# Loading x transposed as well, projecting the wide branch channel by channel, and a new order of work on all engines

## The chip, the cores and the metric

The kernel runs on one core of a Trainium2 chip, in one launch. The metric is device time in microseconds (us). The kernel before took 179.55 us, the median of two runs (178.99 and 180.11). The engines are TensorE (PE; its weight loads are PEld), VectorE (DVE), ScalarE (ACT), GpSimd (POOL) and SyncE (SP), which issues most of the transfers.

## The reference

One decoder layer over x of 1024 tokens by 128 features, all in float32. Three blocks, each added to x:

```
x = x + attn(layernorm(x))       # windows of 10 and 20 tokens, shifted by 5 and 10
x = x + xattn(ctx, layernorm(x)) # causal attention over the first 1024 rows of ctx; values = keys
x = x + moe(layernorm(x))        # a shared expert and 8 experts, top 2 of 8, 256 hidden units each

# in attn, with residual = its input:
xi = rmsnorm(x @ down_w + down_b, norm1_w)      # 64 wide, split into two branches of 32 channels
qkv = (xw @ qkv_w + qkv_b).reshape(..., 3, 8 heads, 4)
a = softmax(q k / 2 + rpb bias + shift mask);  o = a v;  o = o @ proj_w + proj_b
x = residual + concat(o1, o2) @ up_w + up_b
out = x + gelu(rmsnorm(x, norm2_w) @ ffn_w1 + b1) @ ffn_w2 + b2
```

"Narrow" below is the branch with windows of 10 tokens (b = 0), "wide" the one with windows of 20 (b = 1).

## The kernel before, in words

The 1024 tokens lie in 8 tiles of 128. Most stages run in two halves (h = 0, 1); the first stage cuts at tile 5 (`PARTS`), where the first half of the windows ends. Nothing loops at run time: each engine has an order of calls written out by hand (POOL L510 to L534, ACT L737 to L840, DVE L1130 to L1258, PE L1615 to L1772), and the engines meet through semaphores. An engine runs its list strictly in order, so a call that waits holds all calls behind it. Nearly all matmuls are issued by one helper (L1264), so views by line put them under that line, and they are told apart by the tiles they read.

**Front.** SP issues the loads in the order x part 0, x part 1, constants, ctx, bias, moe_w1, late, moe_w2, moe_b2 (L408 to L416). ACT issues `first` (down weights, centring matrix, identity) and the small weights. PE centres the down weights (`centre`), turns x tile by tile with 8 transposes (`x_columns`, L1284 to L1289), ACT copies the result (`xT_copy`), and PE multiplies it by the centred down weights (`xi_rows`). DVE takes the moments of x, POOL makes the reciprocal roots (`rstd`: a tensor_scalar, then a power), DVE scales, adds the bias, squares and sums (`xi_squares`) and normalises (`xi_norm`). PE turns the result into columns (`channels`), ACT or DVE copies these into `winT`.

**Windows.** `qkv_rows` projects: for each position i in a window and each group g of heads, one small matmul whose stationary operand is the set of window slots and whose moving operand are the 48 (narrow) or 24 (wide) columns of weights. That is 20 matmuls for a half of the narrow branch and 80 for a half of the wide one. Each float32 matmul stands in the trace as two records. ACT copies the result (`qkv_copy`). The wide tensor is [128, 12 channels, 20 positions, 2 heads]; a channel's 40 values lie side by side. DVE multiplies q and k for each of the 4 head channels (`window_product`), PE sums these products by matmuls with half an identity (`qk_sum`) and adds the bias table. DVE takes the maximum and subtracts it (`window_scores`), ACT exponentiates, DVE multiplies by v (`window_weighted`), PE sums (`value_sum`), DVE divides (`window_values`). In half 1 the four products are first added pairwise on DVE (`window_pairs`). In between PE makes the keys of the cross attention (`keys`, `scores_side`, `v_rows`).

**Middle and end.** Projection, feed-forward, cross attention tile by tile (`scores`, `row_max`, `softmax`, `p_columns`, `pT_copy`, `values`, `x2_tile`), then for each half the nine experts: `hidden` (six passes of 512 columns an expert), a gelu on ACT, `output` (16 records of 128 columns an expert) into one of two banks, and `moe_add` on DVE. `hidden` needs the weights split in a high and a low part: `w1_high` on ACT, `w1_low` in three cuts on POOL. After the last expert of a half SP stores each tile as its `moe_add` ends. POOL further makes xs (x plus the bias of the feed-forward; `xs_begin`, `xs_add`) and xn (the layernorm of x; `xn_tiles`).

## Time and profile before

| | |
|---|---|
| median of the two runs shown | 179.55 us |
| time of the profiled execution | 178.97 us |
| its span, first to last instruction | 177.1 us |
| PE busy | 161.9 us (91%), 1290 matmul records |
| DVE busy | 113.0 us (64%) |
| ACT busy | 86.1 us (49%) |
| POOL busy | 41.9 us (24%) |
| bytes moved | 5.41 MB, nearly all in the first 17 us |

The time has 1.87 us beside the span. The page's line of slices shows PE at nine tenths or more in most of the 40 slices (4.4 us each), DVE high in the first half and between three and six tenths in the second. A busy PE is not PE at its peak, since ends of matmuls are modelled and a record's duration overlaps the next one's.

### The profile page before, as it was taken

How to read it: one execution, taken by the hardware profiler on the slowest of the kernel's cores; microseconds unless marked ns; L12 is line 12 of the kernel's file. 1: busy time of each engine (PE TensorE's matmuls, PEld its weight loads, DVE VectorE, ACT ScalarE, POOL GpSimd, SP SyncE). 2: the span in 40 equal slices, each digit the busy share in tenths (PEclk: the TensorE clock that was granted, in tenths of full speed). 3: DMA queues.
4: the chain of work that ended last, by engine and by line, in shares of the span. 5: the costliest groups of instructions: out<-in, count | busy, mean ns of one | idle time of the engine just before them, and what ended most of it. 6: DMA issues, size and time to landing. Idle time of an engine off the chain costs nothing.

```text
span 177.1 us, 3364 instructions
## 1 busy us (share of the span) xinstructions
PE 161.9 (91%) x1290; PEld 132.4 (75%) x1290; DVE 113.0 (64%) x277; ACT 86.1 (49%) x156; POOL 41.9 (24%) x59
## 2 busy tenths in 40 slices
PE   0899999999989588999799999999999999999991
PEld 0774785879976234988458877879999989879990
DVE  6564599797697988884966359535337736613442
ACT  2333161533263257075765558777942259462330
POOL 2576049995000700020750200110011000000000
PEclk9999999996999858999999999999999999999999
DMA  6996000000000000000000000000000002000002
GB/s 177 279 332 269 4 6 0 4 4 0 0 2 0 0 0 4 0 0 0 0 6 2 0 0 4 0 0 0 4 0 0 0 6 59 2 0 4 0 0 59
DMA packets 2588, 5.41 MB, mean 31 GB/s; under 512 B 321, under 2 KB 1835, under 8 KB 2316
## 3 DMA queue, kind: packets, MB, share of 16 engines
q1 hardware_dynamic: 2256, 4.91, 8.7%
q10 hardware_dynamic: 316, 0.29, 0.5%
q8 instruction: 10, 0.16, 0.4%
q14 instruction: 6, 0.05, 0.1%
HBM read 4.67 MB, written 0.52 MB: 29 GB/s over the span
## 4 chain that ended last, share of the span: by engine, by line
PE 83%; DVE 7%; ACT 3%; issue 2%; DMA 2%; POOL 0%; DVEq 0%
PE ps L1264 76%; DMA first_sb<-in_first 2%; DVE prod L920 2%; PE ps L1523 2%; PE ps L1315 1%; ACT ox L631 1%; DVE prod L930 1%; PE ps L1288 1%; PE ps L1457 1%; PE ps L1451 1%; DVE xcT L989 1%; DVE stat L968 1%; DVE vn L972 1%; DVE xl L1061 1%; PE ps L1413 1%
## 5 line engine op out<-in xcount | busy, mean ns | idle before, releaser
L732 ACT ACTIVATE hid<-ps,consts_sb 128x512 f32<-128x512 f32 x36 | 24.1, 687 | 27.2 <-PE ps L1264 26.9
L1264 PEld LDWEIGHTS ps<-moe_w_sb,hid 128*128 128x128 f32 x288 | 34.2, 192 | 1.1
L1264 PE MATMUL ps<-moe_w_sb,hid 128*128 128x128 f32 x288 | 34.6, 275 | 0.0
L1126 DVE SCALAR_TENSOR_TENSOR acc<-ps,wts,acc 128x128 f32<-128x128 f32 x64 | 18.0, 343 | 13.1 <-PE ps L1264 13.1
L920 DVE TENSOR_TENSOR prod<-qkv 128x800 f32<-128x800 f32 (+1 forms) x16 | 14.8, 967 | 4.0 <-ACT qkv L585 2.3
L444 POOL TENSOR_SCALAR rstd<-mv 128x1 f32<-128x1 f32 (+3 forms) x12 | 2.4, 196 | 60.9 <-DVE mv L1055 34.9
L1264 PE MATMUL ps<-prod,half_ident 128*128 128x400 f32 x36 | 14.7, 532 | 2.0 <-DVE prod L930 2.0
L1264 PE MATMUL ps<-xf_hi,w_hi 128*128 128x512 f32 x36 | 16.2, 451 | 0.0
L1264 PE MATMUL ps<-xf_lo,w_hi 128*128 128x512 f32 x36 | 14.2, 394 | 0.0
L1264 PE MATMUL ps<-xf_hi,w_lo 128*128 128x512 f32 x36 | 14.1, 392 | 0.0
L1264 PE MATMUL ps<-prod,first_sb 128*128 128x200 f32 x70 | 13.8, 361 | 0.0
L446 POOL TENSOR_TENSOR rstd<-rstd,minus_half 128x1 f32<-128x1 f32 (+3 forms) x16 | 13.2, 825 | 1.3
L952 DVE TENSOR_TENSOR prod<-prod,qkv 128x800 f32<-128x800 f32 (+1 forms) x16 | 11.9, 807 | 2.3 <-ACT prod L618 2.3
L1264 PEld LDWEIGHTS ps<-prod,first_sb 128*128 128x128 f32 x70 | 13.3, 210 | 0.1
L1264 PEld LDWEIGHTS ps<-prod,half_ident 128*128 128x128 f32 x36 | 6.5, 196 | 5.8 <-issue 2.9
L462 POOL TENSOR_SCALAR xn<-x_sb,mv,rstd 128x128 f32<-128x128 f32 x8 | 10.7, 1348 | 0.0
L1264 PE MATMUL ps<-v_sb,prT 128*128 128x128 f32 x72 | 9.6, 278 | 0.0
L1264 PE MATMUL ps<-gT,x1T 128*128 128x512 f32 (+3 forms) x24 | 9.5, 497 | 0.0
L1264 PEld LDWEIGHTS ps<-v_sb,prT 128*128 128x128 f32 x72 | 8.8, 191 | 0.9 <-issue 0.7
L631 ACT ACTIVATE ox<-vn 32x160 f32<-32x160 f32 (+1 forms) x12 | 4.0, 334 | 11.1 <-DVE vn L972 10.8
L1264 PEld LDWEIGHTS ps<-xf_lo,w_hi 128*128 128x128 f32 x36 | 6.8, 188 | 1.6
L498 POOL TENSOR_TENSOR xs<-xs,xp 128x512 f32<-128x512 f32 x2 | 2.8, 1400 | 21.5 <-DVE xp L996 21.5
(157 smaller groups left out, 285.6 us busy)
## 6 DMA issues: line engine op xcount, KB each, us to landing
moe_w_sb<-in_moe_w SPq DMA_DIRECT2D x2, 1152.0 KB, 11.3
pr<-in_ctx SPq DMA_DIRECT2D x1, 576.0 KB, 7.7
out<-acc SPq DMA_DIRECT2D x8, 64.0 KB, 1.6
late_sb<-in_late SPq DMA_DIRECT2D x1, 404.0 KB, 11.9
ffn_hids<-in_bias SPq DMA_DIRECT2D x1, 369.7 KB
x_sb<-in_x SPq DMA_DIRECT2D x1, 320.0 KB, 3.5
x_sb<-in_x SPq DMA_DIRECT2D x1, 192.0 KB, 3.9
first_sb<-in_first ACTq DMA_DIRECT2D x1, 160.0 KB, 3.6
```

Source lines behind the costliest of these rows:

```text
L444: step(pool.tensor_scalar(dst, src, scale, eps, ALU.mult, ALU.add))
L446: pool.tensor_tensor(dst, dst, minus_half[:, 0:dst.shape[1]], ALU.pow).then_inc(ready, 1)
L462: pool.tensor_scalar(xn[:, t, :], x_sb[:, t, :], mv[:, t, 0:1], rstd0[:, t:t + 1], ALU.subtract, ALU.mult).then_inc(xn_ready, 1)
L498: pool.tensor_tensor(xs[:, hs, :], xs[:, hs, :], xp[h][:], ALU.add).then_inc(xs_ready, 1)
L631: act.activation(ox[b][r, 0:w, g * n:(g + 1) * n], vn[b][r].rearrange("p (i c) -> p i c", c=n), ACT.Copy).then_inc(ox_ready[b], 1)
L732: act.activation(hid[:, k % DEEP, c, :], ps[:, c, :], ACT.Gelu, bias=cols_sb[:, i:i + 1]).then_inc(moe_h_ready, 1)
L920: product = dve.tensor_tensor(prod[b][:, d, :].rearrange(SHAPE, i=w, h=nh), spread(q, 1, w), spread(k, 2, w), ALU.mult)
L930: dve.tensor_tensor(prod[b][:, 0:2, :], prod[b][:, 0:2, :], prod[b][:, 2:4, :], ALU.add).then_inc(qk_ready[b], 1)
L952: dve.tensor_tensor(prod[b][:, d, :].rearrange(SHAPE, i=w, h=nh), sc[b].rearrange(SHAPE, i=w, h=nh), spread(v, 2, w), ALU.mult).then_inc(w ...
L1126: dve.scalar_tensor_tensor(acc[:, g, :], ps[:, slot_bank(n), t * D:(t + 1) * D], wts[h][:, t, e:e + 1], acc[:, g, :], ALU.mult, ALU.add).t ...
L1264: return pe.matmul(dst, lhs, rhs, start=start, stop=stop)
L1523: last = pe.transpose(ps[:, pT_bank(t, n), (k - a) * P:(k - a + 1) * P], pr[:, t % 2, key_at(t, k):key_at(t, k) + P], ident)
```

## The change

- **Loads.** A second copy of x, transposed by the host (`xT`, 128 features by 1024 tokens, 512 KB), is loaded in the same two parts, each right behind its part of x, the constants after the first pair. `x_columns` and `xT_copy` are gone; `xi_rows` waits for its part of the load, and part 0 goes to bank 1, part 1 to bank 3.
- **Wide projection.** `qkv_columns(h, a)` is one matmul for 10 positions: stationary are 128 columns of weights (four groups of 24 channels, each padded to 32), moving are 320 columns (10 positions by 32 slots). Channels come out on the partitions. DVE turns them in blocks of 32 by 32 (`window_turn`, one instruction for each of the four, PSUM to SBUF), which gives [slot, position, 32 channels]. 4 matmuls stand in the place of 160. A channel's 2 heads then lie together, with a step of 32 values from position to position. The wide `qkv_copy` calls are gone.
- **First norm.** DVE writes x*x/64 beside a column of 1e-6 and sums 65 columns, so POOL's `rstd1_pow` is the power alone.
- **POOL.** `xs_begin` moves behind both `rstd1_pow`; the three `w1_low` cuts are spread out and wait for `qk_sum` results (cuts 0 and 1 for the first wide and narrow sum, cut 2 for the second wide sum); `xs_add` waits for the second narrow sum; the order of `rstd2_pow`, `rstd3_pow` and `rstd4_pow` calls changes.
- **Last output.** The last expert of half 1 writes its four tiles to banks 4 to 7, and PE signals tile by tile (`last_ps`), where before it signalled once after all four.
- **Order.** All four lists are new. The front of each is below. `keys` and `scores_side` move behind the first sums, the second half's cross attention is pulled ahead of much of the experts' work, and `output` calls stand one `hidden` later.

```diff
@@ sync
             for n, part in enumerate(PARTS):
+                cols = slice(part.start * P, part.stop * P)
                 sp.dma_start(x_sb[:, part, :], x[:, part, :]).then_inc(ld_x[n], 16)
-            sp.dma_start(consts_sb[:], consts).then_inc(ld_vec, 16)
+                sp.dma_start(xT_sb[:, cols], xT[:, cols]).then_inc(ld_xT[n], 16)
+                if n == 0:
+                    sp.dma_start(consts_sb[:], consts).then_inc(ld_vec, 16)
@@ gpsimd
             def rstd1_pow(n):
                 pool.wait_ge(ss_ready, n + 1)
-                rstd(rstd1[:, PARTS[n]], ss[:, PARTS[n]], 1.0 / DI, 1e-6, rstd1_ready)
+                part = PARTS[n]
+                pool.tensor_tensor(rstd1[:, part], ss[:, part], minus_half[:, part], ALU.pow).then_inc(rstd1_ready, 1)
             def w1_low(a):
                 pool.wait_ge(w1_high_ready, 1)
+                if a < 2:
+                    pool.wait_ge(qk_ps[1 - a], 1)
+                else:
+                    pool.wait_ge(qk_ps[1], 2)
             def xs_add(h):
                 pool.wait_ge(xp_ready, h + 1)
+                pool.wait_ge(qk_ps[0], 2)
...
             rstd0_pow(0)
-            xs_begin()
             rstd0_pow(1)
             rstd1_pow(0)
             rstd1_pow(1)
+            xs_begin()
+            w1_low(0)
             clear()
-            w1_low(0)
-            w1_low(1)
             narrow()
             xn_tiles()
-            w1_low(2)
+            rstd2_pow(0)
             xs_add(0)
-            rstd2_pow(0)
+            w1_low(1)
             rstd3_pow(0)
+            rstd2_pow(1)
             xs_add(1)
-            rstd2_pow(1)
             rstd4_pow(0)
             rstd4_pow(1)
+            rstd3_pow(1)
             rstd4_pow(2)
+            w1_low(2)
             rstd4_pow(3)
-            rstd3_pow(1)
@@ scalar, the order of its front
             half_copy()
             downc_copy()
-            xT_copy(0)
-            xT_copy(1)
+            window_cols(0, 0)
+            window_cols(1, 1)
+            bias_split()
             wqc_copy()
-            bias_split()
-            k_copy()
-            window_cols(0, 0)
-            qkv_copy(1, 0)
             window_cols(0, 1)
             w1_high()
-            qkv_copy(0, 0)
-            window_cols(1, 1)
+            qkv_copy(0)
             window_exp(1, 0)
             pu_copy()
+            k_copy()
             g_copy()
-            qkv_copy(0, 1)
             window_exp(0, 0)
@@ vector
+            def window_turn(h, a):
+                dve.wait_ge(qkv_ps[1], 2 * h + a + 1)
+                i = slice(10 * a, 10 * a + 10)
+                dve.transpose(qkv20[h][:, i, :].rearrange("p i c -> p (i c)"),
+                              ps[:, 4 * h + a, 0:320]).then_inc(qkv_ready[1], 1)
...
             xi_squares(0)
+            xi_norm(0)
             xi_squares(1)
-            xi_norm(0)
             window_cols20()
-            bias_low()
             xi_norm(1)
+            window_turn(0, 0)
+            window_turn(0, 1)
             window_product(1, 0, 0)
             window_product(1, 0, 1)
+            bias_low()
             window_product(1, 0, 2)
             window_product(1, 0, 3)
             window_product(0, 0, 0)
+            window_turn(1, 0)
+            window_turn(1, 1)
...
+            xp_norm(0)
             window_scores(1, 1)
-            xp_norm(0)
             window_scores(0, 1)
@@ tensor
+            def qkv_columns(h, a):
+                br = BRANCHES[1]
+                qkv_waits(1, h)
+                cols = winT[1][:, h * XCOLS:h * XCOLS + br["slots"] * br["w"]]
+                cols = cols.rearrange("p (s i) -> p i s", i=br["w"])
+                mm(ps[:, 4 * h + a, 0:320].rearrange("p (i s) -> p i s", s=br["slots"]), qkvw_sb[:, QKV:QKV + P],
+                   cols[:, 10 * a:10 * a + 10, :]).then_inc(qkv_ps[1], 1)
...
             centre()
-            x_columns(0)
-            x_columns(1)
             xi_rows(0)
-            query_centre()
             xi_rows(1)
-            keys(0)
-            keys(1)
             channels(1, 0)
             channels(0, 0)
-            scores_side(0)
-            qkv_rows(1, 0)
-            scores_side(1)
+            query_centre()
+            qkv_columns(0, 0)
+            channels(1, 1)
             channels(0, 1)
-            qkv_rows(0, 0)
+            qkv_columns(0, 1)
+            qkv_columns(1, 0)
+            qkv_columns(1, 1)
+            qkv_rows(0)
             qk_sum(1, 0, 0)
             qk_sum(1, 0, 1)
             qk_sum(1, 0, 2)
-            channels(1, 1)
             qk_sum(1, 0, 3)
+            keys(0)
+            keys(1)
+            proj_up()
+            qkv_rows(1)
             qk_sum(0, 0, 0)
             qk_sum(0, 0, 1)
-            proj_up()
-            qkv_rows(1, 1, 0, 10)
-            qkv_rows(1, 1, 10)
             qk_sum(0, 0, 2)
             qk_sum(0, 0, 3)
+            scores_side(0)
+            scores_side(1)
+            value_sum(1, 0)
             v_rows()
-            qkv_rows(0, 1)
-            value_sum(1, 0)
             value_sum(0, 0)
@@ output of an expert
+                elif (h, e) == LAST:
+                    pe.wait_ge(x2_ready, NT)
...
                 for t in range(TH):
                     for c in range(NC):
-                        last = mm(ps[:, slot_bank(n), t * D:(t + 1) * D], hid[:, k % DEEP, c, t * P:(t + 1) * P],
+                        last = mm(output_cols(h, e, t), hid[:, k % DEEP, c, t * P:(t + 1) * P],
                                   moe_w2_sb[:, e, c, :], start=(c == 0), stop=(c == NC - 1))
-                last.then_inc(moe_ps, 1)
+                    if (h, e) == LAST:
+                        last.then_inc(last_ps, 1)
+                    elif t == TH - 1:
+                        last.then_inc(moe_ps, 1)
```

## Rows read from the trace of the kernel before

**Rows 1.** Busy time by stretch: stretch, length, then each engine's busy us, PEclk, DMA

```profile
24.33:40.61 16.28, 16.28 (x247) 11.79 (x245) 14.57 (x14) 5.55 (x14) 15.86 (x13) 0.99 0.01 2
40.61:49.20 8.59, 8.58 (x42) 8.27 (x40) 6.04 (x10) 2.82 (x8) 1.70 (x1) 0.82 0.00 0
...
58.00:60.00 2.00, 0.06 (x1) 0.09 (x1) 2.00 (x2) 0.65 (x5) 1.83 (x3) 1.00 0.00 0
60.00:69.00 9.00, 7.37 (x13) 2.98 (x14) 8.11 (x10) 4.33 (x6) 0.97 (x1) 0.62 0.00 0
...
76.00:95.15 19.15, 17.02 (x111) 13.01 (x111) 12.81 (x48) 13.29 (x36) 7.11 (x13) 1.00 0.00 1
95.15:173.33 78.18, 78.16 (x545) 69.02 (x543) 40.11 (x131) 43.53 (x65) 4.16 (x10) 1.00 0.02 5
```

**Rows 2.** PE in the timeline: start, duration of the run of records, what

```profile
4.91 1.92 PE L1288 MATMUL ps<-first_sb,x_sb 128*128 128x128 f32 x8
...
7.51 2.39 PE L1264 MATMUL ps<-downc,acc 128*128 128x64 f32 x10 [0.69 <-ACT acc L563]
...
11.67 3.73 PE L1264 MATMUL ps<-pr 128*128 128x512 f32 x4
...
15.19 1.89 PE L1315 MATMUL ps<-first_sb,xi 128*32 128x128 f32 x10
...
16.92 1.02 PE L1264 MATMUL ps<-kT,pr 128*128 128x512 f32 x2
17.87 2.69 PE L1264 MATMUL ps<-qkvw_sb,prT 33*32 33x24 f32 x160
...
33.07 2.67 PE L1264 MATMUL ps<-qkvw_sb,prT 33*32 33x24 f32 x160
...
38.12 2.56 PE L1264 MATMUL ps<-qkvw_sb,hid 33*64 33x48 f32 x40
```

**Rows 3.** DVE and POOL in the timeline, the front's chain

```profile
10.00 0.49 DVE L879 TENSOR_TENSOR xi<-ps,rstd 128x320 f32<-128x320 f32 x1 [3.10 <-issue]
...
12.45 1.31 POOL L446 TENSOR_TENSOR rstd<-rstd,minus_half 128x5 f32<-128x5 f32 x1
...
16.57 0.76 DVE L900 TENSOR_SCALAR prT<-ps,consts_sb 32x530 f32<-32x530 f32 x1 [2.21 <-PE ps L1315]
...
21.22 3.70 DVE L920 TENSOR_TENSOR prod<-qkv 128x800 f32<-128x800 f32 x4 [2.07 <-ACT qkv L585]
```

**Rows 4.** DVE in the timeline, single operations beside POOL and alone

```profile
25.16 1.86 DVE L920 TENSOR_TENSOR prod<-qkv 128x400 f32<-128x400 f32 x1 [0.24 <-ACT qkv L585]
26.94 2.17 DVE L920 TENSOR_TENSOR prod<-qkv 128x400 f32<-128x400 f32 x1
...
55.67 0.56 DVE L920 TENSOR_TENSOR prod<-qkv 128x400 f32<-128x400 f32 x1
...
57.86 1.94 DVE L930 TENSOR_TENSOR prod<-prod 128x800 f32<-128x800 f32 x1
```

**Rows 5.** POOL in the timeline, beside them

```profile
24.75 3.93 POOL L474 TENSOR_TENSOR w_lo<-moe_w_sb,w_hi 128x768 fp32r<-128x768 f32 x2 [8.61 <-ACT w_hi L599]
...
57.42 1.53 POOL L498 TENSOR_TENSOR xs<-xs,xp 128x512 f32<-128x512 f32 x1 [15.11 <-DVE xp L996]
```

**Rows 6.** Groups by line and shape: count, busy us, mean ns, idle before

```profile
L989 DVE TENSOR_TENSOR xcT<-ps,xcT 128x156 f32<-128x156 f32 x2 | 0.8, 430 | 0.6 <-ACT xcT L651 0.6
...
L989 DVE TENSOR_TENSOR xcT<-ps,xcT 128x104 f32<-128x104 f32 x2 | 0.6, 337 | 0.0
```

**Rows 7.** The end in the timeline

```profile
173.42 1.12 DVE L1126 SCALAR_TENSOR_TENSOR acc<-ps,wts,acc 128x128 f32<-128x128 f32 x4 [0.66 <-PE ps L1264]
...
175.12 0.43 SPq L422 DMA_DIRECT2D out<-acc  x1
```

**Rows 8.** The page's DMA issues: KB each, us to landing

```profile
pr<-in_ctx SPq DMA_DIRECT2D x1, 576.0 KB, 7.7
```

**Rows 9.** Value sums of 200 columns at the full clock, PE in the timeline

```profile
70.88 5.24 PE L1264 MATMUL ps<-prod,first_sb 128*128 128x200 f32 x30
```

More of the change, by code:

```diff
@@ L84, in spread, with decoder_layer @@
     return ap.broadcast_to(shape)
-def decoder_layer(nc, x, ctx, first, consts, proj_up, up_w, qkv_w, bias, late, moe_w1, moe_w2,
+def decoder_layer(nc, x, xT, ctx, first, consts, proj_up, up_w, qkv_w, bias, late, moe_w1, moe_w2,
                   moe_b2, out):
@@ L884, in xi_squares @@
                 settle()
-                step(dve.tensor_tensor(xi2[:, part, :], xi[:, part, :], xi[:, part, :], ALU.mult))
+                step(dve.scalar_tensor_tensor(xi_sq[:, part, 0:DI], xi[:, part, :], 1.0 / DI, xi[:, part, :],
+                                              ALU.mult, ALU.mult))
                 settle()
-                dve.tensor_reduce(ss[:, part], xi2[:, part, :], AX.X, ALU.add).then_inc(ss_ready, 1)
+                dve.tensor_reduce(ss[:, part], xi_sq[:, part, :], AX.X, ALU.add).then_inc(ss_ready, 1)
             def xi_norm(n):
@@ L1282, in query_centre @@
                 mm(ps[:, 7, DI:DI + P], wqT_sb, down_sb[:, DI:DI + P]).then_inc(wqc_ps, 1)
[L1284 to L1289 removed]
             def xi_rows(n):
[L1292 removed]
+                pe.wait_ge(ld_xT[n], 16)
                 pe.wait_ge(downc_ready, 1)
@@ L1661, in _ @@
             value_sum(0, 1)
-            x1_columns(0)
             out_columns(1, 1)
-            scores(0)
-            scores(1)
             out_columns(0, 1)
             out_project(1, 1)
+            out_project(0, 1)
+            x1_columns(0)
+            scores(0)
+            to_tokens(1)
+            scores(1)
+            scores(2)
             p_columns(0, 0)
-            out_project(0, 1)
             p_columns(1, 0)
-            scores(2)
+            scores(3)
+            h_columns(1)
@@ L1672, in _ @@
             values(0)
-            to_tokens(1)
-            scores(3)
+            ffn_hidden(1, 0)
             p_columns(2, 0)
+            ffn_hidden(1, 1)
             values(1)
+            ffn_output(1)
+            xf_columns(0)
+            values(2)
+            x1_columns(1)
             p_columns(3, 0)
-            values(2)
-            h_columns(1)
+            scores(4, 0)
+            scores(4, 1)
+            scores(5, 0)
             values(3)
-            ffn_hidden(1, 0)
-            xf_columns(0)
+            p_columns(4, 0)
@@ L1683, in _ @@
             xf_columns(1)
-            ffn_hidden(1, 1)
             xf_columns(2)
+            scores(5, 1)
+            p_columns(4, 1)
+            values(4)
             xf_columns(3)
-            ffn_output(1)
+            scores(6, 0)
+            p_columns(5, 0)
             hidden(0, 0, 0)
+            scores(6, 1)
+            p_columns(5, 1)
             hidden(0, 0, 1)
-            x1_columns(1)
             router_logits(0)
             hidden(0, 1, 0)
-            scores(4, 0)
-            scores(4, 1)
@@ L1695, in _ @@
             hidden(0, 1, 1)
+            output(0, 0)
+            values(5)
+            scores(7, 0)
             hidden(0, 2, 0)
-            output(0, 0)
-            scores(5, 0)
-            p_columns(4, 0)
-            scores(5, 1)
+            p_columns(6, 0)
             hidden(0, 2, 1)
-            p_columns(4, 1)
+            hidden(0, 3, 0)
+            p_columns(6, 1)
+            scores(7, 1)
+            hidden(0, 3, 1)
             output(0, 1)
-            scores(6, 0)
-            p_columns(5, 0)
@@ L1706, in _ @@
-            scores(6, 1)
-            values(4)
-            hidden(0, 3, 0)
-            hidden(0, 3, 1)
-            p_columns(5, 1)
+            values(6)
+            hidden(0, 4, 0)
             output(0, 2)
+            p_columns(7, 0)
+            hidden(0, 4, 1)
             weight_rows(0)
-            hidden(0, 4, 0)
-            values(5)
+            hidden(0, 5, 0)
+            hidden(0, 5, 1)
+            p_columns(7, 1)
             expert_bias(0)
-            scores(7, 0)
-            scores(7, 1)
@@ L1718, in _ @@
-            p_columns(6, 0)
-            hidden(0, 4, 1)
-            hidden(0, 5, 0)
-            p_columns(6, 1)
-            hidden(0, 5, 1)
             output(0, 3)
+            output(0, 4)
             hidden(0, 6, 0)
-            output(0, 4)
             hidden(0, 6, 1)
-            p_columns(7, 0)
-            values(6)
-            p_columns(7, 1)
+            values(7)
             hidden(0, 7, 0)
+            output(0, 5)
+            hidden(0, 7, 1)
+            hidden(0, 8, 0)
             xf_columns(4)
-            hidden(0, 7, 1)
@@ L1733, in _ @@
-            values(7)
-            hidden(0, 8, 0)
-            output(0, 5)
-            hidden(0, 8, 1)
-            output(0, 6)
             xf_columns(5)
             xf_columns(6)
+            output(0, 6)
             xf_columns(7)
+            hidden(0, 8, 1)
             output(0, 7)
-            output(0, 8)
             hidden(1, 0, 0)
```

270 lines of the change are left out of this document (144 added, 126 removed).

## The prediction

> **What bounds the kernel now.** I read the busy time by stretch first [rows 1]. From 95.15 to 173.33 us PE is busy 78.16 of 78.18 us at the full clock, with DVE and ACT at about half: this stretch is PE's, and nothing that only helps another engine shortens it. From 76 to 95.15 PE is busy 17.02 of 19.15 us, so 2.1 us are waits. From 49 to 76 the bound is DVE: it is busy 8.11 of the 9 us from 60 on, and all of the 2 us before, in which PE stands (0.06 us busy). From 24.33 to 49.2 PE is the bound again (16.28 of 16.28, 8.58 of 8.59). The front up to 24.33 is a relay over all engines, and much of PE's work there runs at half pace: two 512-column matmuls (four records) took 3.73 us at 11.67, one took 1.02 us at 16.92 [rows 2]. The granted clock falls twice more, to a mean of 0.82 over 40.61 to 49.20 and 0.62 over 60 to 69 [rows 1]; its two levels are 2.4 and 1.2 GHz, and the means mix them.
>
> So three things can pay: PE work that is removed, the front's relay, and the last stores. The profiled execution had a span of 177.1 us and a time of 178.97, 1.87 more; it lies 0.58 us under the median of 179.55. The sum is made on the span.
>
> **The front, to the first wide product sum (now 24.33).** The eight transposes (1.92 us) and the two copies behind them go [rows 2]. The weights are centred and copied by about 5.4 us. The transposed part 0 is 320 KB more in front; the load of ctx, 576 KB, lands 7.7 us after its issue behind everything else [rows 8], so I put the added 512 KB at about 1.8 us for ctx and those behind it, which nobody in the new order needs before 14 us, and at none for part 0, issued second. `xi_rows(0)` then starts at 5.5 instead of 7.51 and takes 2.39, to 7.9 [rows 2]. DVE's four operations of 0.49 us take 2.1 with their gaps (10.00 to 12.1 now), to 10.0 [rows 3]. POOL's power is 1.31 us [rows 3]; the operation ahead of it, 0.3 us with its gap, is gone, and so is the queueing behind `xs_begin`: 11.4. From the end of that power (13.76) to the start of the wide window copy (16.57) it is 2.8 us now, then 0.76 for the copy [rows 3]: 15.0 in the new kernel against 17.33, a gain of 2.3.
>
> Then PE: four wide matmuls of 320 columns. By the 512-column rows one is 0.64 us at full pace and 1.17 at half [rows 2]. They stand for 160 + 160 records of 2.69 and 2.67 us. Six transposes at 0.19 (1.1), and the narrow half 0, 2.56 us at full pace [rows 2], by twice that at most at half, more likely 3.6, since such small matmuls are not all streaming. With 0.4 for hand-overs that makes 21.6 at full pace, 24.8 at half. I take 22.6, nearer to full pace, because before the pace had doubled by 16.9. **Gain 1.7**, ends -0.5 and 2.7.
>
> DVE's turns are not in the trace. The nearest row is the PSUM operation of 320 columns, 0.49 us [rows 3]; below by no more than a fifth, above by two. I take 0.49, the same size from the same memory. The first two stand where ACT's copy stood (0.57 in the trace, one on the path), so nothing; the other two, 1.0 us, fall where DVE would wait for the sums on PE. If that cover were gone they cost 1.0.
>
> **From there to the last value sum (49.20).** PE gains the keys (2 x 1.02) and their second product (2 x 1.02), 4.1 us at full pace, and loses the wide half 1 (2.67) and three transposes (0.5). **Loss 1.0.** ACT now makes the second key copy ahead of the narrow exponential; the value sum of the wide branch and v's transposes cover that wait, about 2 us. The slow clock cost 8.58 minus 7.0 us, for 40 records of 200 columns where 30 took 5.24 [rows 1, 9]. It came right behind the 40 narrow records and eight transposes, which the new order parts. I take three quarters of 1.6: **gain 1.2**, ends 0 and 1.6.
>
> **Middle, 49 to 76.** `window_pairs` of the narrow branch took 1.94 us beside POOL's `xs_add` of 1.53 [rows 4, 5]; by its 800 elements it should be 0.99. The new wait keeps the two apart: 0.95 back. Against it, `w1_low(1)` moves here. Two of these cuts ran over 3.93 us, and DVE's two products beside them took 1.86 and 2.17 where one alone is 0.56 [rows 4, 5]: 2.9 us for two, 1.45 for one. There it was hidden behind PE; here it falls on the weighting, which is the path. The `xs_add` calls wait behind the same sums, beside operations that read PSUM. Some 0.5 comes from PE's wait at 58 [rows 1]. **Zero**, ends -1.5 and 2. `xp_norm` ahead of `window_scores` costs 0.67 us to one and gives it to the other.
>
> **76 to 95.** The second half's attention now fills in; of 2.1 us of waits I take **1.2**, ends 0 and 2.1. `w1_low(2)`, 2.0 us of POOL, stands ahead of `rstd4_pow(3)` and all of the first `hidden` waits for it; scores of the second half cover it. If they do not, it costs up to 2.0. From 95 on, nothing to gain: **zero**, ends -2 and 0.
>
> **The end.** PE is done at 173.33; four adds take 1.12 from 173.42, and the last store is issued at 175.12 [rows 7]. With a signal for each tile only the last add (0.35 us, 0.1 of hand-over) follows PE: the issue comes 0.45 us after PE, not 1.8. **Gain 1.3**, ends 0.9 and 1.4.
>
> Sum: 1.7 - 1.0 + 1.2 + 0 + 1.2 + 0 + 1.3 = 4.4 us. Span 172.7, time **174.6**, 2.8% under the median. A measurement of this kernel can tell 2% from no change, which lies at 175.96 and 183.14.
>
> **A rule against the change.** The moving operand of the new matmuls steps 20 values from column to column; that of the 512-column rows steps one. No row shows it; twice the plain row bounds it above (0.64 more each, 2.6 us in all), nothing below, and I take 0. The Trainium skill, SBUF — State Buffer, in the section on the DMA port swizzle, says that an SBUF line is 16 bytes and wants at least two hits for full bandwidth; this operand hits each line once, so by the rule the sum would be nearer to 2 than to 4.4. No run here shows it yet.
>
> **The rivals.**
> - *The clock* (0.20). Before 24 us the new PE has a wait of 2.7 us (9.2 to 11.9) and no 512-column work, which before stood from 11.67 to 15.4, just ahead of the doubling of the pace [rows 2]. If half pace lasts into the wide product sums, the front is at its lower end (-2.2 against my value) and half of the 6.2 us of sums take 1.5 us longer: 174.6 + 3.7 = 178.3. For it: those rows. Against: PE is busy throughout from 15 on. The Trainium skill (TensorE: Matmul & The Clock Gate, What's actually happening) says that the throttled state is the default and that activity releases it; that points the same way.
> - *All waits go* (0.14). Neither fall of the clock returns: 0.4 more at 49, 1.4 in the middle, 0.9 from 76 to 95, and 0.4 in the front: 171.5.
> - *Expert stretch gives it back* (0.09). The second half's cross attention makes PE wait for ACT's switches between exponential and gelu; PE has no slack there [rows 1]. 2 us there and 1.2 not gained: 177.8.
> - *Slower* (0.08). The wide q, k and v are now read in pairs that stand 32 values apart. The strided adds take 430 and 337 ns for 156 and 104 elements [rows 6], 1.8 ns an element against about 1.0 for the wide products (3.70 us for four of 800 [rows 3]). If the eight wide products and eight weightings run so, each costs 0.6 more, 9.6 us, nearly all on DVE's path: 184.2. It decides from about 0.5 us an operation. Against it: pairs fill half a line, those adds step by single values.
> - That the change does not do what it says is small: fewer matmuls and no transposes are plain in the code.
>
> **Numbers.** The forecast's case has 0.49, of which 0.06 lies above 175.96. Faster: 0.43 + 0.14 = 0.57. Slower: 0.08, and 0.01 from the clock. Same: the rest, 0.34. The range leaves out the slower case and the tails: 171.0 to 179.2; the forecast's own is 172.6 to 176.6.
>
> **What would show it.** The first L1264 record on `prod` and `half_ident` at 21.6 to 23, not 24.33. A turn at 0.49. Wide products at 0.93. Narrow pairs at 1.0. The first 200-column sum at 39 to 40. PE's last record near 170.2, and the last store issued 0.45 behind it. I am wrong if PEclk is 0.5 in new places before 40, if wide products take 1.4, or if PE shows waits behind 95.

## The result, and the profile after

The changed kernel takes **188.52 us** in the median (187.33 to 189.92, 11 runs) beside 179.76 (176.01 to 183.11, 10 runs) of the kernel before: ratio **1.062**, 95% interval 1.054 to 1.070. I had said 174.6, and no higher than 179.2. It is slower, for which I had given 9 in 100. One and the same kernel varies by some us with the granted clock, so the last part of the experiments compares executions of equal clock. The profiled execution has a span of 185.6 us and a time of 187.4. From the busy time of its page:

```profile
PE 160.8 (87%) x970; PEld 128.7 (69%) x970; DVE 117.5 (63%) x282; ACT 83.2 (45%) x152; POOL 40.1 (22%) x57
```

Where the 8.5 us of span went, by the start of the same step in both (the later kernel's time second): first wide product sum 24.33, 25.40; the first half's last window values 49.34, 52.02; the second half's 77.10, 79.29; last PE record's end 173.33, 182.37. So 1.1 us are lost in the front, 1.6 up to the end of the first half, 0.5 come back in the middle, **6.9 are lost behind 79 us**, and 0.5 comes back at the end.

**The front.** PE and DVE in the timeline of the changed kernel: start, duration, engine, line, operation; in brackets the idle time ahead and who ended it. The last row is of the busy time by stretch (columns as under "Behind 60 us").

```profile
14.98 1.67 PE L1306 MATMUL ps<-prT,qkvw_sb 33*128 33x320 f32 x2
17.22 1.46 PE L1353 MATMUL ps<-first_sb,xi 128*32 128x128 f32 x6 [0.57 <-DVE xi L920]
18.61 4.34 PE L1306 MATMUL ps<-prT,qkvw_sb 33*128 33x320 f32 x6
22.88 2.58 PE L1306 MATMUL ps<-qkvw_sb,hid 33*64 33x48 f32 x40
25.40 2.96 PE L1306 MATMUL ps<-prod,half_ident 128*128 128x400 f32 x4
...
13.67 0.76 DVE L927 TENSOR_SCALAR prT<-ps,consts_sb 32x530 f32<-32x530 f32 x1
...
17.09 0.50 DVE L939 STREAM_TRANSPOSE qkv<-ps 128x320 f32<-128x320 f32 x1
...
20.87 1.89 DVE L954 TENSOR_TENSOR prod<-qkv 128x800 f32<-128x800 f32 x2
...
24.00:26.00 2.00, 2.00 (x27) 1.80 (x25) 1.97 (x3) 0.48 (x1) 0.00 (x0) 1.00 0.00 0
```

The window copy is done at 14.43, three us earlier than in [rows 3]. From there PE needs 11 us to the first sum. Each channels-first matmul is two records; the four take 1.67 + 4.34 = 6.0 us, against 5.36 for the 320 small records that they replace [rows 2]. The granted clock in the profile's rows is no help here: it reads 1.00 from the start to 38 us, yet the 400-column records at 25.40 take 0.74 us each, where those of the kernel before at 24.33 take 0.40, and a transpose takes 0.24 (1.46 for six), where keys_gate below has 0.14. In the kernel before it also reads 1.00 at 11.67, where the records took twice the later time [rows 2]. Before the first change of level that the profile records, half pace is seen in durations only. Below, "half pace" means such durations, and a granted clock of 0.50 one that the profile gives.

**Behind 60 us.** Busy time by stretch: length, then busy us and instructions of PE, PEld, DVE, ACT, POOL, then the granted clock.

```profile
60.00:76.00 16.00, 10.98 (x43) 7.34 (x42) 14.59 (x18) 7.21 (x15) 4.27 (x4) 0.89 0.00 1
...
79.29:110.26 30.97, 23.62 (x146) 17.60 (x146) 21.27 (x65) 17.54 (x43) 9.63 (x16) 1.00 0.01 2
...
110.26:182.37 72.11, 72.11 (x510) 64.75 (x508) 36.02 (x118) 39.00 (x58) 2.99 (x8) 1.00 0.02 5
```

From the second half's last window values to the first expert's `hidden` PE waits 7.35 us here. The same stretch of the kernel before:

```profile
77.10:95.18 18.08, 16.21 (x107) 12.44 (x106) 11.75 (x42) 12.26 (x33) 7.11 (x13) 1.00 0.00 1
```

There it waits 1.87. The first `hidden` is 15.1 us later (95.18 to 110.26); 6 us of that are PE work that now stands ahead of it (72.11 behind it, not 78.15), the rest is the 9 us by which PE ends later. Of the 6.9 us lost, 5.5 are thus waits of PE; the other 1.4 are busy time of PE beyond the 6.0 that moved, and were not traced. What is late first is the first half's own attention: ACT's copy of its transposed x (`x1T_copy(0)`), and with it the scores and softmax that used to fill PE's waits. The copy before, and after:

```profile
76.81 0.60 ACT L673 ACTIVATE x1T<-ps 128x512 f32<-128x512 f32 x1
...
84.68 0.60 ACT L699 ACTIVATE x1T<-ps 128x512 f32<-128x512 f32 x1 [0.30 <-PE ps L1527]
```

That copy is 7.9 us late, the first `hidden` 15.1. The chain that ended last runs in between through the second half: its feed-forward norm on DVE (89.87), its feed-forward on PE (93.11 to 98.3), `x1T_copy(1)` (99.80), `row_max` and softmax (101.89 to 105.5). The feed-forward stood ahead of the first `hidden` before, too; `x1T_copy(1)` and what follows it are new there.

**Holds between POOL and DVE.** Four operations of DVE in the changed kernel, each with POOL's beside it:

```profile
14.73 2.44 DVE L920 TENSOR_TENSOR xi<-xi,rstd 128x192 f32<-128x192 f32 x1 [0.31 <-POOL rstd L492]
...
14.60 2.35 POOL L480 TENSOR_TENSOR xs<-x_sb,consts_sb 128x1024 f32<-128x1024 f32 x1
...
66.39 3.38 DVE L986 TENSOR_TENSOR prod<-prod,qkv 128x800 f32<-128x800 f32 x2
...
66.21 1.81 POOL L503 TENSOR_TENSOR w_lo<-moe_w_sb,w_hi 128x768 fp32r<-128x768 f32 x1
...
89.87 1.75 DVE L1036 TENSOR_TENSOR sq<-xp,rstd 128x512 f32<-128x512 f32 x1 [0.87 <-POOL rstd L469]
...
89.81 1.27 POOL L528 TENSOR_TENSOR xs<-xs,xp 128x512 f32<-128x512 f32 x1
...
102.75 1.71 DVE L1059 TENSOR_TENSOR nmx<-nmx,rstd 128x1 f32<-128x1 f32 x1
...
102.63 1.81 POOL L503 TENSOR_TENSOR w_lo<-moe_w_sb,w_hi 128x768 fp32r<-128x768 f32 x1
```

Alone they take 0.36, 1.9, 0.66 and 0.16 us. In no pair does DVE's operation end before POOL's. After the last one PE waits 1.86 us for a softmax (bracket of its record at 105.52). Together they are some 6 us of DVE time. Two of them, at 89.87 and 102.75, lie on the chain above. My first theory was that these holds are the loss; the rivals were the middle's order and the front.

### The profile page after: what moved, and what is told of

The parts are those of the page before. It is cut to its first block, busy times and chain, and to the rows that moved or that the text cites. A ratio compares the mean times of both kernels' runs of the same rounds, so it can differ in the third digit from the quotient of the medians.

```text
span 185.6 us, 2733 instructions
## 1 busy us (share of the span) xinstructions
PE 160.8 (87%) x970; PEld 128.7 (69%) x970; DVE 117.5 (63%) x282; ACT 83.2 (45%) x152; POOL 40.1 (22%) x57
## 4 chain that ended last, share of the span: by engine, by line
PE 49%; DVE 11%; ACT 3%; issue 1%; POOL 1%; DVEq 0%; POOLq 0%
PE ps L1306 45%; DVE prod L986 3%; PE ps L1573 2%; DVE sq L1036 1%; DVE prod L993 1%; DVE acc L1163 1%; DVE nmx L1059 1%; DVE prod L976 1%; DVE stat L974 1%; ACT x1T L699 1%; ACT sq L684 1%; PE ps L1527 1%; ACT ox L657 1%; POOL rstd L469 1%; ACT pr L708 1%
## 5 line engine op out<-in xcount | busy, mean ns | idle before, releaser
L1306 PE MATMUL ps<-prod,half_ident 128*128 128x400 f32 x36 | 16.6, 596 | 1.0 <-DVE prod L964 1.0
L986 DVE TENSOR_TENSOR prod<-prod,qkv 128x800 f32<-128x800 f32 (+1 forms) x16 | 13.4, 896 | 2.5 <-ACT prod L644 2.5
L1306 PE MATMUL ps<-xf_lo,w_hi 128*128 128x512 f32 x36 | 14.2, 393 | 0.0
L1306 PE MATMUL ps<-prod,first_sb 128*128 128x200 f32 x70 | 12.4, 334 | 1.2 <-DVE prod L993 1.2
L1306 PEld LDWEIGHTS ps<-prod,first_sb 128*128 128x128 f32 x70 | 11.8, 190 | 2.0 <-DVE prod L993 1.5
L954 DVE TENSOR_TENSOR prod<-qkv 128x800 f32<-128x800 f32 (+1 forms) x16 | 11.9, 772 | 0.1
L1306 PEld LDWEIGHTS ps<-prod,half_ident 128*128 128x128 f32 x36 | 7.6, 226 | 6.1 <-issue 3.9
L469 POOL TENSOR_TENSOR rstd<-rstd,minus_half 128x1 f32<-128x1 f32 (+3 forms) x14 | 10.6, 754 | 1.2
L708 ACT ACTIVATE pr<-ps,nmx,rstd 128x128 f32<-128x128 f32 (+7 forms) x8 | 6.6, 824 | 5.2 <-DVE nmx L1059 5.2
L503 POOL TENSOR_TENSOR w_lo<-moe_w_sb,w_hi 128x768 fp32r<-128x768 f32 x3 | 5.4, 1812 | 16.0 <-PE ps L1306 16.0
L1573 PE MATMUL ps<-first_sb,pr 128*128 128x128 f32 x36 | 6.0, 276 | 3.1 <-ACT pr L708 2.9
```

The costliest lines, as they stand in the source:

```text
L469: pool.tensor_tensor(dst, dst, minus_half[:, 0:dst.shape[1]], ALU.pow).then_inc(ready, 1)
L503: pool.tensor_tensor(w1_lo[:, e], moe_w1_sb[:, e], w1_hi[:, e].bitcast(F32), ALU.subtract).then_inc(w1_low_ready, 1)
L708: act.activation(pr[:, t % 2, 0:n], score_cols(t), ACT.Exp, bias=nmx[:, t:t + 1], scale=rstd3[h][:, t % TH:t % TH + 1], accum_out=den[:, t ...
L954: product = dve.tensor_tensor(prod[b][:, d, :].rearrange(SHAPE, i=w, h=nh), spread(q, 1, w), spread(k, 2, w), ALU.mult)
L986: dve.tensor_tensor(prod[b][:, d, :].rearrange(SHAPE, i=w, h=nh), sc[b].rearrange(SHAPE, i=w, h=nh), spread(v, 2, w), ALU.mult).then_inc(w ...
L1306: return pe.matmul(dst, lhs, rhs, start=start, stop=stop)
```

## The experiments

The lists of the four engines were recombined: "old" means in the order of the kernel before. Times are medians; a ratio is to the kernel before on the same chip.

**pool_old.** The changed kernel with POOL's list and waits of before:

```diff
-xs_begin after rstd1_pow(1); w1_low(1) after xs_add(0); w1_low(2) after rstd4_pow(2)
+xs_begin after rstd0_pow(0); w1_low(0), (1) before narrow(); w1_low(2) before xs_add(0)
-pool.wait_ge(qk_ps[...], ...)   # in w1_low and xs_add
```

> The changed kernel with POOL's list and waits as before (only the root for the second half's layernorm keeps its place ahead of the third small root, which the new order needs). Collision theory: POOL's moved two-tensor operations hold DVE up in four places of the changed trace, 2.0 us at the second norm, 1.4 at the weighting, 1.1 at the second feed-forward norm, 1.6 at a [128x1] maximum; without them 183 to 185 us. Order theory: those holds are covered, the loss is the new order of the middle on PE, ACT and DVE; 187 to 188.5 us. Clock theory (half pace before 28 us): 187 to 188.5 us.

188.33 us, 1.070 (1.063 to 1.076): nothing won. `xi_norm(1)` is back at 0.36 us, but three wide products at 23.86 now take 5.68 beside `w1_low`, and the narrow pairs 1.94. The holds moved rather than went. So POOL's new list is not what loses; what the holds would give back if they went altogether, this run does not show.

**rest_old.** The changed kernel with PE's order of before behind `value_sum(0, 0)`, ACT's behind `ot_copy(0, 0)`, DVE's behind `window_pairs(0, 1)`:

```diff
-value_sum(0,1) out_columns(1,1) out_columns(0,1) out_project(1,1) out_project(0,1) x1_columns(0) scores(0)
+value_sum(0,1) x1_columns(0) out_columns(1,1) scores(0) scores(1) out_columns(0,1) out_project(1,1) p_columns(0,0)
```

> The changed kernel with the order of before on PE, ACT and DVE from behind the first half's value sums on (PE: behind value_sum(0, 0); ACT: behind ot_copy(0, 0); DVE: behind window_pairs(0, 1)); POOL keeps the new order but for the last large root, and the front keeps all of the change. Order theory: the 6 us lost between 79 and 110 us come back, 182 to 183.5 us. Collision theory: POOL's holds stay, 186 to 188 us. Clock theory: 187 to 188.5 us.

183.02 us, 1.037 (1.022 to 1.052), against 188.52 and 1.062: 5.5 us won by order alone. First `hidden` at 100.60.

**both_old.** Both edits, so what is left is the change's front and end.

> Both of the above: new front with its loads, wide projection, turns and tile-wise end, old order behind and POOL's old list and waits. Collision and order theory together: only the front's clock and the key copy ahead of the exponential are left against the removed PE work; 178 to 181 us. Clock theory: the front alone costs as much as all, 186 to 188 us.

181.98 us, 1.033 (1.023 to 1.042). The front costs 3% by itself: the first half's last values stand at 53.03, 3.7 us behind those of before.

**pool_new.** The kernel before with the change's POOL list and waits.

> The kernel before with only POOL's new list and waits (last large root kept late). Collision theory: 182 to 184 us, since xs_begin now meets DVE's norm and two w1_low cuts and xs_add meet DVE in the middle, which is its path. Order theory and clock theory: 179 to 180.5 us, as before.

182.08 us, 1.034 (1.026 to 1.043). The narrow pairs take 0.99 as predicted, yet 3 us are lost: `w1_low(1)` beside the weighting, `xs_add(1)` beside `xp_norm(1)` (1.57). On the old order POOL's moves cost 3 us, on the new one nothing that shows (pool_old). Why was not tested; PE and DVE wait there for other things.

**order_new.** The middle's order from the other side: the kernel before with the change's order behind the first half's value sums.

```diff
 value_sum(0, 1)
-x1_columns(0)
 out_columns(1, 1)
...
 out_project(0, 1)
+x1_columns(0)
```

> The kernel before, front and all, with the change's order of the work behind the first half's value sums on PE, ACT and DVE, and POOL's old list (rstd3_pow(1) one place earlier). Theory, the middle order is dear (it puts the first half's x1_columns, scores and softmax behind the second half's output projection): the taking away of that order from the changed kernel won 5.5 us, so here it must cost about as much: ratio 1.025 to 1.035 over the kernel before, ACT's first x1T copy 4 to 8 us later than the kernel before's 76.8, PE with some 6 us more waits before the first hidden matmul. Rival, the order is only dear behind the change's front, where DVE and POOL run late: ratio within 1.01.

185.43 us in the median (181.99 to 187.68), 5.3 over its batch's 180.10. Its front is the old one (first sum at 23.77), its `x1T_copy(0)` stands at 84.77, 8 us late, the first `hidden` at 107.79. Its windows, columns as above:

```profile
69.00:76.00 7.00, 4.03 (x28) 3.87 (x29) 6.93 (x9) 2.66 (x4) 0.00 (x0) 1.00 0.01 2
76.00:95.15 19.15, 15.44 (x92) 11.92 (x90) 11.71 (x35) 11.35 (x30) 4.42 (x7) 1.00 0.00 0
95.15:107.79 12.64, 11.31 (x74) 8.71 (x74) 9.70 (x34) 7.19 (x16) 3.41 (x8) 1.00 0.01 2
```

PE waits 5.0 us from 76 to 107.79, and 3.0 of the 7 us ahead of it, where DVE is busy 6.93. The order costs 5.3 us where it is put in and 5.5 where it is taken out. At equal mean clock it is 3.3 to 3.9 us of span at 0.98 (180.2 against 176.3 to 176.9) and some 5.2 at 0.96 (183.6 against 178.2 to 178.7). So the middle's order as a whole is shown to be the cause. That it is the late `x1_columns(0)` in it is read from the traces, not shown: both runs exchange the whole list, which also puts more of the second half ahead of the first `hidden`.

**keys_early.** both_old with `query_centre` and both `keys` straight behind `xi_rows(1)`, where PE waited.

```diff
 xi_rows(1)
+query_centre() keys(0) keys(1)
 channels(1, 0)
```

> both_old with PE's query centring and two key matmuls moved back ahead of the channel transposes, where the kernel before has them (ACT makes the centred query right behind the down weights). Clock theory: the 512-column passes fill PE's wait before 12 us and bring full pace by 17 to 20 us instead of 31, the first wide scores by 31 instead of 34.4 us, the time 178 to 180 us against 182.0. Rival (the front is late because of its chain of DVE, POOL and PE, not the pace): the keys delay the channels by 1 to 2 us, 182.5 to 184 us.

181.33 us, 1.024 (1.012 to 1.035). The first sum hardly comes earlier (25.49, in both_old 25.73): the wait on PE was not what held it.

**idle_cols.** both_old with three further 512-column matmuls on zeros, whose output nobody reads, behind `xi_rows(1)`, `channels(0, 0)` and `qkv_columns(0, 0)`.

> both_old with three 512-column matmuls on zeros added in PE's front (one in its wait behind xi_rows(1), one behind the first channels, one behind the first wide matmul); they compute nothing that is used. Clock theory: full pace arrives before 20 us, and although 3 to 5 us of PE work are added the first wide scores come no later than 34.4 us and the time is 180 to 182.5. Chain theory: the added work is simply lost, 183.5 to 186 us.

184.13 us, 1.035 (1.015 to 1.055), first sum at 27.61. They put the first sum back by 1.9 us and buy nothing. Whether operands other than zeros would do more was not tried.

**best1.** The change's operations in a front order of my own (keys first, then the turned branch), POOL's old list but for `xs_begin` behind the powers and `xs_add(0)` held for the sums.

> The change's operations (transposed load, wide projection by channels, turns, tile-wise end) in a front order of my own: keys early, both wide matmuls of half 0 together, both second-half ones late, the second squares ahead of the first norm, xs_begin behind the memsets of clear(), w1_low where the kernel before has it, xs_add(0) behind the second narrow sum and the small root ahead of it; middle and end as before. Clock and order theory: full pace by 17 us, products from 17 to 18 us, first wide scores at 27 to 28 us instead of 30.7, time 174 to 177 us. Rival (removed PE work in the front is not on the path, DVE bounds): 178 to 180 us.

182.17 us, 1.020 (1.007 to 1.033), first sum at 26.24, behind 3.6 us of `scores_side`. This order does not mend the front either, which points to an operation but does not show it.

**tail_only.** The kernel before with banks of its own for the last output and a signal for each tile.

> The kernel before with only the last expert's output in four banks of its own, signalled tile by tile. Prediction's term: the last store is issued 0.45 us after PE's end, a gain of 1.3 us, ratio 0.993. Rival (the adds of the expert before it set the end: DVE starts them 1.8 us before PE ends and they take 1.1, then four adds at 0.29): a gain of 0.6 us, ratio 0.997, the first last add starting 1.5 us before PE's end.

179.69 us beside 180.32: no difference that can be measured. PE ends at 170.13 and the span at 173.3, 3.2 us behind it, where it was 3.8: a gain of 0.6 at the end of the span, as the rival had it.

**xt_load.** The kernel before with the transposed x loaded; nothing else moved.

```diff
+sp.dma_start(xT_sb[:, cols], xT[:, cols]).then_inc(ld_xT[n], 16)
-x_columns(0) x_columns(1)   # PE
-xT_copy(0) xT_copy(1)       # ACT
```

> The kernel before with the transposed x loaded instead of made: no transposes on PE, no copies on ACT; nothing else moved. Theory, what costs in the changed front is the channels-first wide branch, its sums and the keys' later place, not the load: the front is 1.5 to 2 us ahead of the kernel before (first product sum at 22.5 to 23), ratio 0.985 to 1.0. Rival one, the load itself is the cost (x part 1 and the constants land later) or the missing transposes leave PE at half pace for longer: first product sum at 24.5 or later and ratio 1.005 to 1.02.

181.11 us (175.59 to 183.06) beside 180.10: the load costs nothing and gives nothing. The first sum is at 22.73, 1.6 earlier, and PE then sits at half clock from 19.5 to 26.4 us, so `window_scores(1, 0)` stands at 30.86 (30.70 before).

**xt_tail.** xt_load with tail_only's end, `xs_add(0)` held for the second product sums, `rstd2_pow(0)` ahead of it.

> The kernel before with the transposed x loaded, the last expert's output in banks of its own with a signal for each tile, and xs_add(0) held until the narrow branch's second product sums are done (rstd2_pow(0) ahead of it). If the front keeps its gain: 1.5 to 2 for the load, 1 for the narrow pairs, 0.6 to 1.3 for the end: ratio 0.975 to 0.985. If front gains are lost in the clock or in DVE's later work: 0.99 to 1.0.

**177.06 us**, 0.986 (0.977 to 0.995): the only kernel computing the layer that is clear of the one before, by 1.4%. At the fullest clock its spans are 171.9 to 172.6 us, those of before 173.8 to 174.4. It has none of the turned branch.

**made_here.** keys_early with the transposes and their copies back and no extra load.

> keys_early (the changed kernel with the old order of the middle, POOL's old list, and the keys straight behind the first projection), but with the transposed x made on the core again: eight transposes on PE, two copies on ACT, no extra load. It keeps the turned wide branch. Theory one, the half pace of PE between 18 and 29 us comes with the missing transposes and the wait that their absence leaves: here PE holds full pace from 16 or 17 us to 30, the first product sum stands at 23.5 to 24.5, window_scores(1, 0) at about 30.5. Theory two, it comes with the turned branch's own work on PE (eight channels-first matmuls of 320 columns): half pace shows between 18 and 29 here too, and window_scores(1, 0) is at 33 or later.

182.43 us, 1.015 (1.008 to 1.023), first sum at 26.99, half clock from 23.7 to 30.5. Theory two: it is not the missing transposes that make this front late.

**keys_gate.** keys_early with xt_tail's edit to POOL.

> keys_early with xs_add(0) held until the narrow branch's second product sums are done, rstd2_pow(0) ahead of it; it has the change's loaded x, turned wide branch and own banks for the last output. Theory, with the middle order, POOL's moves and the place of the keys undone, what is left of the change is worth nothing more than the load, the end and the pairs: at equal granted clock it stands with xt_tail, ratio 0.985 to 1.005 (0.9 less than keys_early for the pairs). Rival, the turned branch gains by itself: ratio 0.975 or less.

178.94 us, 0.997 (0.993 to 1.001). The pairs are back at 0.99. The turned branch gains nothing: xt_tail, without it, has 177.06. But its PE rows gave a cause away. The pace is full here from 14.2 us on (a transpose takes 0.13 us), the granted clock 1.00 until 21.1, and still:

```profile
16.12 1.54 PE L1302 MATMUL ps<-prT,qkvw_sb 33*128 33x320 f32 x2 [0.58 <-DVE prT L923]
...
18.35 4.24 PE L1302 MATMUL ps<-prT,qkvw_sb 33*128 33x320 f32 x6
```

1.41 us for each of the last three, where I had reckoned 0.64 at full pace. In keys_early the same three ran at a granted clock of 0.50 from 19.1 us on:

```profile
18.83 4.24 PE L1301 MATMUL ps<-prT,qkvw_sb 33*128 33x320 f32 x6
...
20.00:22.00 2.00, 2.00 (x4) 0.94 (x3) 1.53 (x3) 2.00 (x3) 0.00 (x0) 0.50 0.00 0
```

1.41 again, and 1.45 in the changed kernel at half pace: the clock is nearly without effect on them.

**plain_cols.** keys_gate with one operand changed (the same addresses are written; the kernel leaves out the order of the windows, so its output is not the layer's):

```diff
-cols = cols.rearrange("p (s i) -> p i s", i=20); mm(..., cols[:, 10*a:10*a+10, :])
+mm(ps[:, 4*h+a, 0:320], qkvw_sb[:, QKV:QKV+P], winT[1][:, at:at+320])
```

> keys_gate with one line changed: the four channels-first matmuls of the wide branch read 320 neighbouring values instead of every 20th value (the windows' order is then wrong, so the output is not the reference's; the sizes and everything else stay). Theory, the strided operand is what these matmuls cost: in every profile so far they took 1.41 to 1.67 us each, at the full granted clock too (1.54 us at 16.12 in keys_gate, where the clock is full from 14.2 to 21.1), against 0.64 us in my prediction. Here each takes 0.55 to 0.7 us at the full clock, the three in a row 1.9 to 2.1 (4.24 now), and the first product sum stands 2 to 3 us earlier than keys_gate's 25.02. Rival, the form of the matmul (33 rows, a four-byte type) or the clock sets it: 1.4 us each stays.

The same rows of its timeline, and the first sum:

```profile
15.75 0.77 PE L1302 MATMUL ps<-prT,qkvw_sb 33*128 33x320 f32 x2 [0.58 <-DVE prT L923]
...
17.21 2.01 PE L1302 MATMUL ps<-prT,qkvw_sb 33*128 33x320 f32 x6
...
21.65 3.03 PE L1302 MATMUL ps<-prod,half_ident 128*128 128x400 f32 x4
```

0.67 us each, first sum 3.4 us earlier than keys_gate's 25.02, span 174.4 for 176.4, 176.09 us in the median for 178.94 (their batches' medians of before are 180.27 and 180.34). **The stride of the moving operand is what makes these matmuls dear**: 0.74 us a matmul at full pace, 3.0 for the four ahead of the first sum. Of the 3.4 us, 2.0 are left at `window_scores(1, 0)` (32.47 and 30.52) and in the span. This front ran at full pace up to the first sum, the changed kernel's did not. By the prediction's estimate of 1.17 us for a plain one at half pace, 2.1 of the 3.4 us by which the four exceed my 2.6 are half pace and 1.3 the stride; yet with the stride in place full pace would have given almost nothing back (1.45 against 1.41). No run has the plain operand at half pace.

**cols_major.** keys_gate with the window copies writing that order, so that the matmuls read neighbours:

```diff
+dst = winT[1][0:C, h*XCOLS:(h+1)*XCOLS].rearrange("p (i s) -> p s i", s=32)
-dst, src = window_part(1, 0)
+side, (dst, src) = window_parts20(0)   # 10 tokens, then 26 whole windows
```

> keys_gate with the wide branch's window columns stored in the order in which the matmuls read them: the two copies out of PSUM write the stride of 32 values (each in two parts, one of them short), the matmuls read 320 neighbouring values. The outputs are the reference's. Theory as for plain_cols: matmuls 0.55 to 0.7 us each at the full clock; the copies cost at most 0.5 us more each (0.76 now, plus a short operation of 0.1 to 0.2). First product sum 1.5 to 2.5 us earlier than keys_gate's, ratio 0.980 to 0.990 where keys_gate had 0.997. Rival: the stride's cost moves to the copies in full (0.76 to 1.5 or more), and the ratio stays within 0.995 to 1.0.

```profile
15.66 0.21 DVE L940 TENSOR_SCALAR prT<-ps,consts_sb 32x10 f32<-32x10 f32 x1
15.79 1.08 DVE L941 TENSOR_SCALAR prT<-ps,consts_sb 32x520 f32<-32x520 f32 x1
...
19.74 1.31 PE L1320 MATMUL ps<-prT,qkvw_sb 33*128 33x320 f32 x4 [0.40 <-ACT prT L614]
```

Matmuls 0.66 each; the DVE copy 1.08 for 0.76, with the short one 0.4 more. In the profiled execution the relay ahead of the edit ran 1.0 us late (`xi_norm(0)` at 13.80, in keys_gate and plain_cols at 12.78), so I count from there: to `window_scores(1, 0)` it is 19.7 us in keys_gate, 17.7 in plain_cols, 18.2 here. Of the 2.0 us that the stride costs on this path 1.5 come back. In the median that does not show clearly: 178.61 us (176.07 to 180.54) beside 180.27.

**The granted clock over all executions.** Each execution gives a span and a mean clock. The kernel before (63 executions over all batches): 173.8 to 174.4 us at 0.997, 176.1 to 176.3 at 0.98, 178.0 to 179.6 at 0.96; a hundredth of the clock costs 1.4 us. The changed kernel (12): 186.4 to 186.8 at 0.991, 185.5 to 188.0 from 0.973 to 0.981, 187.0 at 0.952: no trend. One reason is that this mean leaves out half pace ahead of the first recorded change, which in the profiled execution lasted until 28 us. Another may be where the falls land: that from 69.1 to 72.5 came while DVE was busy throughout, just ahead of a wait of PE. With each at its fullest clock 12 us lie between them, in the medians 8.8.

## Why the prediction was wrong

**The front's relay: right up to the window copy** (done at 14.43, predicted 15.0). Turns 0.50 us (0.49) and wide products 0.94 (0.93) were right too. **The stage behind the copy was mis-sized**: first product sum at 25.40 where I had 22.6, a loss of 1.1 for a gain of 1.7. The term is the four matmuls, 6.0 us for 2.6. Two causes overlap in it, the stride, which costs 3.0 at full pace by plain_cols, and half pace, which I had taken to be nearly over; at half pace the plain ones would have been 4.7 by my own estimate, so either cause alone leaves most of the loss. The narrow half took 2.58 for 3.6 (2.57 in keys_early at a granted clock of 0.50, 2.56 at full pace [rows 2], so the pace does not touch it), which hid 1.0 of it. `xs_begin`, whose move I took for pure gain, now stands beside `xi_norm(1)` (2.44 for 0.36), and PE waits 0.57 for it.

**The rule I set aside.** I cited the Trainium skill, SBUF — State Buffer, in the section on the DMA port swizzle, on 16-byte lines that want two hits, gave the bound of twice the plain row (2.6 us in all), and then took 0 because no row showed it. The runs agree with the rule, with 1.41 against 0.67 us at full pace; the factor is 2.1, so even that bound was a little low. A bound with a stated mechanism behind it should have gone into the value, or at least into a rival with a chance; the range's slower side lacked it. My slower rival put the stride's cost on DVE's products, where there was none.

**From there to 49: wrong in both terms.** Loss 1.6 where I had a net gain of 0.2. Half pace stays until about 28 in the changed kernel: the four records at 25.40 take 0.74 each, the twelve at 28.56 take 4.20 in all, 0.35 each. That was the clock rival (0.20); it came true, though not by the time that it gave. Its price for the sums was low, too: half of 6.2 us at half pace is 2.6 us more by my rows (0.93 against 0.51 a record), not 1.5. Here some 1.6 us of sums and bias ran at half pace beyond the time of before. Against the 6.9 us behind 79 it is the smaller part of the whole loss. The cover for the keys' copy failed: DVE waits 2.01 us for the narrow exponential (before its weighting at 45.85). A fall of the clock came back (granted clock 0.50 from 38.4 to 41.8); I had counted three quarters of its cost as won. The Trainium skill (TensorE: Matmul & The Clock Gate, What's actually happening) has activity release the clock; idle_cols, keys_early and made_here gave PE more work in the front, and the granted clock was still 0.50 between 25 and 29 us. What puts it there stays open.

**The middle, zero: right** (0.5 won), in the parts that I named: pairs 0.99, `w1_low(1)` on the weighting (the first two take 3.38, 1.5 more than the next two, 1.88). These two leave a loss of 0.5; the 1.0 that brings it to a gain was not traced, so the total owes something to luck.

**76 to 95, a gain of 1.2: the step that failed most.** I counted which work would fill PE's waits and took it that the second half's attention filling in was a gain. I did not follow the first half: its `x1_columns(0)` went behind the whole second output projection, so its scores and softmax came 8 us later, and the first `hidden` now stood in PE's list behind part of the second half's attention as well. PE waited 7.35 us in place of 1.87. That the order of the middle costs this is shown from both sides by rest_old and order_new (5.5 and 5.3 us in the medians); how much each moved call has of it stays open. `w1_low(2)`, which I priced at up to 2.0, acted by another way: it held a [128x1] operation of `row_max`, and through the softmax PE (1.86). But pool_old, without this hold, is no faster.

**Behind the first `hidden`, zero: right**: 72.11 busy of 72.11. But the waits that I had said would refute me behind 95 were there, since that stretch now began at 110. ACT's switches between exponential and gelu, my rival there, number 11 behind 60 us in both kernels.

**The end, 1.3: half of it.** 0.54 here, 0.6 in tail_only and xt_tail. Two terms were missing. DVE works off the expert before and the last one in one run, so it is DVE that sets the first issue at 182.22, no longer PE's end alone. And SP needs 1.76 us for the four issues, 0.44 each, which I left out: the last one starts 1.2 us behind PE's end (1.8 before), though DVE's last add has ended at 182.98. The last row is of the kernel before.

```profile
180.69 2.29 DVE L1163 SCALAR_TENSOR_TENSOR acc<-ps,wts,acc 128x128 f32<-128x128 f32 x8 [0.66 <-PE ps L1306]
...
182.22 1.76 SPq L445 DMA_DIRECT2D out<-acc  x4
...
173.80 1.76 SPq L422 DMA_DIRECT2D out<-acc  x4
```

## What to carry to other kernels

When an order changes, follow the item that moved furthest back to whoever consumes it last, rather than counting the work that moved forward: here the new order of the middle cost 3 to 5.5 us, about as much as the 4.4 that I had summed up for the whole change. Price a strided moving operand by a row, and where none exists carry its bound into the range: the one measured here (four-byte values, step 20) took 2.1 times the plain one at full pace. Laying it out where it is written brought back 1.5 of 2.0 us on the path of the profiled execution, though not clearly in the median. Read the pace of early matmuls from their durations as well as from the granted clock. When a hold between engines is removed, look at what the freed operation will stand beside next.

## What the runs showed of the hardware that I had not expected

- A matmul whose moving operand steps 20 four-byte values took 1.41 us at a granted clock of 1.00 (keys_gate) and of 0.50 (keys_early), with neighbours 0.67 at 1.00 (plain_cols); a DVE or ACT copy that writes a stride of 32 values took 1.08 and 1.04 us for 520 and 480 columns, against 0.76 and 0.67 for 530 and 494 plain ones.
- Forty records of 48 columns took 2.56 us at full pace [rows 2] and 2.57 at a granted clock of 0.50 (keys_early).
- POOL's operation on two SBUF inputs holds even a DVE operation of 128x1: 1.71 us for 0.16.
- The granted clock reads 1.00 before its first recorded change even where records take twice as long (0.74 us for 400 columns at 25.40 in the changed kernel, 0.40 at 24.33 before), so the means leave that time out.
- SP issued the four last stores in 1.76 us, 0.44 each, in both kernels.
- Half pace stood in the front (17 to 31 us) in all 11 profiles with the turned branch, by a granted clock of 0.50 in nine and by durations in the changed kernel and both_old, and in three of six with the old one; the mean clock of one unchanged kernel ranged from 0.926 to 0.997 between executions, worth 10 us.
